# Filler products from the constant tile of ones, scores of the first two batches in more banks, loads and three engines' orders changed

## The chip, the cores and the metric

The kernel runs on one core of a Trainium2 chip. The metric is the time of one execution on the device in microseconds (us), as the median of several runs; one more execution was taken with the hardware profiler, and the rows below come from that one. The names of engines: PE is TensorE (matrix products), DVE is VectorE, ACT is ScalarE, POOL is GpSimd, SP only issues transfers.

## What is computed

Two cross-attention layers over the same context, 8 batches, 256 queries of 128 features, 512 context rows of 64 features. Cut to what matters:

```python
# layer 0
q, k, v = x @ Wq + bq, ctx @ Wk + bk, ctx @ Wv + bv
w = softmax(q @ k.T / sqrt(128), axis=1)   # over the 256 queries
x = layernorm(w @ v + x) * gamma + beta
# layer 1
Q, K, V = x @ Wq1 + bq1, ctx @ Wk1 + bk1, ctx @ Wv1 + bv1
w = softmax(Q @ K.T / sqrt(128), axis=-1)  # over the 512 context rows
x = x + (w @ V) @ Wo + bo
```

## The kernel before

Each batch goes through a chain of steps, and each engine has one program written out by hand: a loop over `i` that, in every turn, takes a step of several batches in different stages (`mm_s0(i)` beside `mm_rT(i - 1)` beside `mm_s1(i - 5)` and so on). Engines meet by semaphores only, and each engine runs its program strictly in order, so a step that waits holds everything behind it on that engine.

Layer 0 for one batch: `mm_g0` multiplies the queries by a folded weight (`W0`); the result is split into a rounded part (`round_g0`, ACT, `g0_hh`) and a rest (`low_g0`, DVE, `g0_lq`), and `repeat_g0` (ACT) copies the rounded part to the upper 64 partitions. The context is split in the same way: `round_cT_h1` (DVE) and `round_cT_hl` (ACT, or DVE for batch 0) round it into `cT_h1` and `cT_hl`, and `low_cT` (POOL) subtracts. Batches 6 and 7 get their rounded context by casting DMAs that POOL issues. `mm_s0(b, h)` makes the scores of half `h` (two chunks of 128 context rows by 256 queries) in the buffer `S0`, which has two banks, one for each half. `max0` (DVE) takes the maximum over a half, `exp0` (ACT) the exponential and its sum, `invert_z0` (DVE) the inverse of the sum, `divide_ctx` (POOL) applies it to the context rows, `mm_rT` and `mm_y` (PE) make the attended result, with `copy_rT` (DVE) between them. Batch 0 alone is done in plain float32 without the split. `add_x`, `variance` (DVE), `invert_std` (POOL) and `norm` (half 0 on DVE, half 1 on ACT) are the layernorm.

Layer 1 follows five turns of the loop later: `mm_ynT`, `copy_ynT`, `mm_g1`, the same split (`repeat_g1` on DVE), `mm_s1` into `S1`, `max1`, `exp1`, transposes `mm_w1T` and their copies, `mm_r1T`, `mm_out`, `write_out`. `prepare_products`, `prepare_values` and `prepare_bias` (PE) fold the weights of layer 1 once, in the unused parts of `S1`; `scale_weights`, `scale_bias`, `add_bias_rows` (DVE) and `copy_weights` (ACT) take them out.

`mm_s0(b, h)` waits for `w0_ready[h]` of batch `b - 1`: the exponentials of the batch before must have left the bank. Ahead of the first load's arrival PE runs filler products on a tile `warm` that DVE has set to zero. All loads stand in SP's queue, in the order in which they are written, except the first context, which ACT issues.

Of the kernel before, what the change touches and what calls it, by code (L numbers as in the profile page):

```python
# [55 lines left out]
WARM = (10, 3, 1)  # L56
# [3 lines left out]
LOADS = [(0, 1), (1, 2), (2, 3), (3, 4), (4, 6), (6, 8)]  # L60


def build(nc, xT, xr, ctxT, ctx, packA, packB, wv0, residual, out):
    es = ExitStack()
    with es:
# [23 lines left out]
        warm = sb("warm", [P, T], mybir.dt.bfloat16)  # L89
# [66 lines left out]
        pwarm = S0[:, 2]  # L156

# [24 lines left out]
        warm_ready = sem("warm_ready")  # L182
# [9 lines left out]
        g0_mm, g0_h, g0_l, g0_ready = sem("g0_mm"), sem("g0_h"), sem("g0_l"), sem("g0_ready")  # L192
        s0_mm, nmax0_ready, w0_ready = two("s0_mm"), two("nmax0_ready"), two("w0_ready")
# [22 lines left out]
        @block.sync  # L216
        def _(sp):
            sp.dma_start(pa[:, :], packA).then_inc(pa_in, 16)
            sp.dma_start(xT_sb[:, 0:T], xT[:, 0:T]).then_inc(x_in[0], 16)


            def load_scores(n):
                lo, hi = LOADS[n]
                sp.dma_start(xT_sb[:, lo * T:hi * T], xT[:, lo * T:hi * T]).then_inc(x_in[n], 16)
                sp.dma_start(ctxT_sb[0:L, lo * M:hi * M], ctxT[:, lo * M:hi * M]).then_inc(cT_in[n], 16)

            def load_values(n):
# [22 lines left out]
            sp.dma_start(out[B - 1, P:T], o_sb[:, 1, 1]).then_inc(stored[1], 16)  # L250
            sp.wait_ge(stored[0], 16 * B // 2)
            sp.wait_ge(stored[1], 16 * B // 2)
            sp.wait_ge(stored_last, 16)

        @block.gpsimd
        def _(pool):
# [69 lines left out]
            for i in range(-4, B + 5):  # L326
                if_batch(divide_ctx, i, 0)
                if_batch(invert_std, i - 2)
                if_batch(divide_ctx, i, 1)
                if_batch(residual1, i - 4)  # L330
                if_batch(low_cT, i + 2)
                if i == 1:
                    pool.wait_ge(res_in, 16)
                    pool.tensor_tensor(shift_bc[:, :], res_sb[:, 1], res_sb[:, 2], ALU.add).then_inc(shift_bc_ready, 1)
                if i == 2:
                    cast_cT_h1(5)
                if i == 3:
                    cast_cT_hl(5)

        @block.tensor  # L340
        def _(pe):
            t = nc.tensor

            def keep_busy(products, place):

                for _ in range(products):
                    t.matmul(place, warm[:, 0:P], warm[:, :], start=True, stop=True)  # L347

            pe.wait_ge(warm_ready, 1)
# [36 lines left out]
            def mm_s0(b, h):  # L386
                if b >= 1:
                    pe.wait_ge(w0_ready[h], b)
                if b < FP:
                    pe.wait_ge(g0_f_ready, b + 1)  # L390
                    pe.wait_ge(cT_in[load_of(b)], 16)
                    if b == 0:
                        pe.wait_ge(bias_rows, 1)
                    for c in range(2 * h, 2 * h + 2):
                        last = t.matmul(S0[:, c], ctxT_sb[:, b * M + c * P:b * M + (c + 1) * P], g0_f[:, :], start=True, stop=True)
                    last.then_inc(s0_mm[h], 1)
# [6 lines left out]
                pe.wait_ge(cT_ready, b + 1)  # L403
                if b < EARLY:
                    pe.wait_ge(cT_ra, b)
                    pe.wait_ge(cT_r1, b + 1)
                else:
                    pe.wait_ge(cT_hl_cast[load_of(b)], 16)
                    pe.wait_ge(cT_h1_cast[load_of(b)], 16)
                for c in range(2 * h, 2 * h + 2):  # L410
                    t.matmul(S0[:, c], cT_hl[:, b, c * P:(c + 1) * P], g0_hh[:, b % 2], start=True, stop=False)  # L411
                    last = t.matmul(S0[:, c], cT_h1[:, b, c * P:(c + 1) * P], g0_lq[:, b % 2], start=False, stop=True)  # L412
                last.then_inc(s0_mm[h], 1)
# [20 lines left out]
            def mm_s1(b, n):  # L434
                pe.wait_ge(g1_ready, b + 1)
                if b == 0:
                    pe.wait_ge(prep_act, 3)
                    pe.wait_ge(prep_dve, ADDED)
                if b < FP:
                    pe.wait_ge(cT_ready, b + 1)  # L440
# [106 lines left out]
            for i in range(-1, B + 5):  # L547
# [16 lines left out]
                if i == 2:  # L564
                    prepare_products()
# [10 lines left out]
                if_batch(mm_w1T, i - 5, 1)  # L576
                if i == 3:
                    prepare_bias()
# [8 lines left out]
        def _(act):  # L587
# [25 lines left out]
            def exp0(b, h):  # L613

                act.wait_ge(nmax0_ready[h], b + 1)
                if b >= 2:
                    act.wait_ge(rT_mm[h], b - 1)
                    act.wait_ge(rz0_ready[h], b - 1)
                a.activation(w0[:, b % 2, 2 * h], S0[:, 2 * h], ACT.Exp, bias=nmax0[:, b % 2, 2 * h:2 * h + 1],  # L619
                             accum_out=z0[:, b % 2, 2 * h:2 * h + 1])  # L620
                a.activation(w0[:, b % 2, 2 * h + 1], S0[:, 2 * h + 1], ACT.Exp, bias=nmax0[:, b % 2, 2 * h + 1:2 * h + 2],  # L621
                             accum_out=z0[:, b % 2, 2 * h + 1:2 * h + 2]).then_inc(w0_ready[h], 1)

# [63 lines left out]
            for i in range(-3, B + 4):  # L687
                if_batch(norm, i - 2, 1)
                if i == 2:
                    copy_weights()  # L690
                if_batch(round_g0, i + 3)
                if i == -2:
                    round_cT_hl(1)
                    repeat_g0(1)
                if_batch(copy_r1T, i - 5)
                if_batch(copy_w1T, i - 4)
                if_batch(copy_ynT, i - 2)
                if_batch(exp0, i + 2, 0)
# [14 lines left out]
        def _(dve):  # L713
# [3 lines left out]
            v.memset(warm[:, :], 0.0).then_inc(warm_ready, 1)  # L717
# [146 lines left out]
            for i in range(-1, B + 6):  # L864
                if_batch(repeat_g1, i - 6)
                if_batch(variance, i - 4)
# [7 lines left out]
                if_batch(invert_z0, i - 2, 1)  # L874
# [12 lines left out]
                if_batch(max0, i - 1, 1)  # L887
# [63 lines left out]
```

## Time before, and how the profile is read

| | |
|---|---|
| median of 3 runs | 77.89 us (77.45 to 81.54) |
| the profiled execution | 78.09 us |
| its span, first to last instruction | 76.2 us |
| PE, DVE, ACT, POOL busy | 93%, 80%, 73%, 57% of the span |
| clock of TensorE granted | 1.00 |

So 1.89 us of the profiled execution lie outside of the span, and it is 0.20 us above the median. The rows say for each instruction when it started (us from the start of the span), how long it took, which line of the kernel it comes from, and, in square brackets, how long its engine stood idle before it and what ended that. A busy share is a mean over stages with different limits, so the text goes by stretches.

### The profile page before, as it was taken

Reading aid. Unit: us, or ns where it says so; the run is one execution under the profiler, and the core shown is the slowest. Engines: PE = TensorE matmul, PEld = TensorE weight load, DVE = VectorE, ACT = ScalarE, POOL = GpSimd, SP = SyncE. Lnnn points to the kernel's source line nnn. Section 1 sums busy time; section 2 is a strip of 40 time slices with the busy share of each in tenths; the row PEclk is TensorE's granted clock in tenths of the full one; section 3 lists DMA queues with packets and bytes.
Section 4 is the critical chain, followed back from the end, with each engine's and each line's share of the span. In section 5 each row is a group of like instructions: output and inputs, shape, how many; then the busy total and the mean of one; then the engine's idle time right before and its main releaser. Section 6 shows DMA issues by size and latency. Waiting matters only on the chain.

```text
span 76.2 us, 1721 instructions
## 1 busy us (share of the span) xinstructions
PE 70.7 (93%) x434; PEld 51.7 (68%) x434; DVE 60.8 (80%) x180; ACT 55.7 (73%) x161; POOL 43.7 (57%) x84
## 2 busy tenths in 40 slices
PE   4999789999989969999999999999999989999970
PEld 3757474978758638688569947856976758486940
DVE  4456868599988899999968995976988988797640
ACT  3316899999999967999995987475278694939420
POOL 5938339386998949967964745652830890510200
DMA  0798889999934040000000020020002020100222
GB/s 11 241 256 243 223 245 311 181 266 182 322 101 131 0 138 4 0 0 0 0 0 9 0 69 0 0 69 4 0 14 63 0 73 0 46 23 0 77 69 69
DMA packets 5943, 6.55 MB, mean 86 GB/s; under 512 B 621, under 2 KB 4526, under 8 KB 5934
## 3 DMA queue, kind: packets, MB, share of 16 engines
q1 hardware_dynamic: 5550, 5.72, 28.5%
q0 software_dynamic: 160, 0.52, 2.3%
q10 hardware_dynamic: 224, 0.20, 0.8%
q8 instruction: 4, 0.07, 0.4%
q14 instruction: 5, 0.04, 0.2%
HBM read 5.39 MB, written 1.05 MB: 85 GB/s over the span
## 4 chain that ended last, share of the span: by engine, by line
PE 66%; ACT 16%; DVE 8%; issue 6%; DVEq 0%; ACTq 0%
PE WT L459 10%; PE WT L511 10%; PE bank L477 8%; PE S L445 5%; PE S L446 5%; PE S L347 4%; PE bank L432 4%; ACT w L621 4%; ACT w L619 4%; PE bank L535 4%; ACT g_hh L611 3%; PE bank L382 3%; PE WT L523 3%; ACT cT_hl L659 3%; DVE nmax L759 3%
## 5 line engine op out<-in xcount | busy, mean ns | idle before, releaser
L511 PE MATMUL WT<-w,ctxz 128*65 128x256 f32 x64 | 15.3, 381 | 0.0
L511 PEld LDWEIGHTS WT<-w,ctxz 128*65 128x65 f32 x64 | 8.4, 137 | 5.2 <-issue 1.2
L759 DVE TENSOR_REDUCE nmax<-S 128x2 f32<-128x512 f32 x16 | 10.9, 682 | 1.0 <-PE S L412 0.8
L273 POOL TENSOR_TENSOR ctxz<-ctx_sb,rz 128x130 f32<-128x130 f32 x16 | 7.2, 449 | 7.4 <-DVE rz L766 7.2
L639 ACT ACTIVATE w<-S,nmax 128x512 f32<-128x512 f32 x16 | 11.0, 687 | 0.2 <-DVE nmax L792 0.2
L792 DVE TENSOR_REDUCE nmax<-S 128x1 f32<-128x512 f32 x16 | 10.8, 677 | 0.2 <-PE S L446 0.2
L264 POOL TENSOR_TENSOR cT_hl<-ctxT_sb,cT_h 64x512 fp32r<-64x512 f32 x8 | 10.1, 1264 | 1.6 <-DVE cT_h L843 1.6
L646 ACT ACTIVATE w1T<-WT 128x512 f32<-128x512 f32 x8 | 4.8, 597 | 8.3 <-PE WT L459 8.3
L302 POOL TENSOR_TENSOR x1b<-x1g,bias_bc 128x256 f32<-128x256 f32 x8 | 5.8, 726 | 7.8 <-DVE o_sb L815 7.5
L459 PE MATMUL WT<-ident,w 128*128 128x128 f32 x64 | 9.7, 276 | 0.0
L411 PE MATMUL S<-g_hh,cT_hl 128*128 128x256 f32 x28 | 8.7, 332 | 1.0 <-ACT w L621 0.7
L459 PEld LDWEIGHTS WT<-ident,w 128*128 128x128 f32 x64 | 7.5, 140 | 3.1 <-issue 1.8
L619 ACT ACTIVATE w<-S,nmax 128x256 f32<-128x256 f32 x16 | 7.5, 471 | 0.5 <-DVE nmax L759 0.2
L445 PE MATMUL S<-cT_hl,g_hh 128*128 128x512 f32 x16 | 7.8, 489 | 0.0
L621 ACT ACTIVATE w<-S,nmax 128x256 f32<-128x256 f32 x16 | 7.5, 470 | 0.0
L412 PE MATMUL S<-g_lq,cT_h 97*128 97x256 f32 x28 | 7.3, 282 | 0.0
L411 PEld LDWEIGHTS S<-g_hh,cT_hl 128*128 128x128 f32 x28 | 5.3, 190 | 2.3 <-ACT w L621 1.9
L477 PE MATMUL bank<-w1T,ctx_sb 128*64 128x256 f32 x48 | 6.5, 391 | 0.3 <-issue 0.3
L446 PE MATMUL S<-cT_h,g_lq 97*128 97x512 f32 x16 | 6.4, 398 | 0.0
L283 POOL TENSOR_SCALAR var_eps<-mv 128x2 f32<-128x2 f32 x8 | 1.6, 197 | 7.9 <-DVE mv L777 7.8
L805 DVE COPY w1T<-WT 128x512 f32<-128x512 f32 x8 | 5.4, 677 | 0.8 <-PE WT L459 0.8
L298 POOL TENSOR_TENSOR x1g<-yn,res_sb 128x256 f32<-128x256 f32 x8 | 5.9, 735 | 0.0
(99 smaller groups left out, 165.0 us busy)
## 6 DMA issues: line engine op xcount, KB each, us to landing
out<-o_sb SPq DMA_DIRECT2D x7, 128.0 KB, 1.8
ctx_sb<-in_ctx SPq DMA_DIRECT2D x4, 130.0 KB, 4.0
ctx_sb<-in_ctx SPq DMA_DIRECT2D x2, 260.0 KB, 8.8
xT_sb<-in_xT SPq DMA_DIRECT2D x4, 128.0 KB, 3.6
x_sb<-in_xr SPq DMA_DIRECT2D x4, 128.0 KB, 4.0
xT_sb<-in_xT SPq DMA_DIRECT2D x2, 256.0 KB, 6.8
ctxT_sb<-in_ctxT SPq DMA_DIRECT2D x2, 256.0 KB, 7.8
x_sb<-in_xr SPq DMA_DIRECT2D x2, 256.0 KB, 8.9
```

The source lines that it names most:

```text
L264: pool.tensor_tensor(cT_hl[0:L, b], ctxT_sb[0:L, b * M:(b + 1) * M], cT_h1[0:L, b].bitcast(F32), ALU.subtract).then_inc(cT_ready, 1)
L411: t.matmul(S0[:, c], cT_hl[:, b, c * P:(c + 1) * P], g0_hh[:, b % 2], start=True, stop=False)
L445: t.matmul(S1[:, n], g1_hh[:, b % 2, n * P:(n + 1) * P], cT_hl[:, b], start=True, stop=False)
L446: t.matmul(S1[:, n], g1_lq[:, b % 2, n * P:(n + 1) * P], cT_h1[:, b], start=False, stop=True).then_inc(s1_mm[n], 1)
L459: last = t.transpose(WT[:, n, c], w1[:, b % 2, n, c * P:(c + 1) * P], ident[:, :])
L477: last = t.matmul((R1T_5 if b == 5 else R1T)[half], ctx_sb[:, b, c, 0:L], w1T[:, b % 2, c], start=(c < 2), stop=(c >= 2))
L511: last = t.matmul(RT, ctxz[:, b % 2, c], w0[:, b % 2, c], start=(c == 0), stop=(c == NM - 1))
L619: a.activation(w0[:, b % 2, 2 * h], S0[:, 2 * h], ACT.Exp, bias=nmax0[:, b % 2, 2 * h:2 * h + 1], accum_out=z0[:, b % 2, 2 * h:2 * h + 1])
L621: a.activation(w0[:, b % 2, 2 * h + 1], S0[:, 2 * h + 1], ACT.Exp, bias=nmax0[:, b % 2, 2 * h + 1:2 * h + 2], accum_out=z0[:, b % 2, 2 * h ...
L639: a.activation(w1[:, b % 2, n], S1[:, n], ACT.Exp, bias=nmax1[:, b % 2, n:n + 1], accum_out=z1[:, b % 2, n:n + 1]).then_inc(w1_ready[n], 1)
L759: v.tensor_reduce(nmax0[:, b % 2, 2 * h:2 * h + 2], S0[:, 2 * h:2 * h + 2], AX.X, ALU.max, negate=True).then_inc(nmax0_ready[h], 1)
L792: v.tensor_reduce(nmax1[:, b % 2, n:n + 1], S1[:, n], AX.X, ALU.max, negate=True).then_inc(nmax1_ready[n], 1)
```

## The change

The filler products read a tile of ones that the program holds anyway; the tile `warm`, its memset and its semaphore go, and there are 11 products in the first stretch instead of 10. The four chunks of batch 0's scores go to four banks (two of `S0`, two of `WT`), each with its own semaphore, maximum and exponential; batch 1's scores go to `S1`. The wait of `mm_s0` on the batch before therefore falls away for batch 1, and batch 2 waits for batch 0. The products that prepare layer 1 (which share `S1`) move behind `mm_rT` of the third turn and wait for batch 1's exponentials; what takes them out of the bank moves a turn or half a turn later. Loads of batches 4 and 5 are split, and scores come ahead of values in SP's queue. On DVE `norm` moves ahead of `variance` and `copy_rT`, the rounding of batch 3's context comes from ACT, and `add_bias_rows` goes earlier; on POOL `low_cT` goes ahead of `residual1`, and batch 1's ahead of batch 0's; on ACT the first roundings are reordered.

```diff
-WARM = (10, 3, 1)
+WARM = (11, 3, 1)
-LOADS = [(0, 1), (1, 2), (2, 3), (3, 4), (4, 6), (6, 8)]
+LOADS = [(0, 1), (1, 2), (2, 3), (3, 4), (4, 5), (5, 6), (6, 8)]
...
+        S0_0 = [S0A[:, 0:T], bank4[:, 0:T], S0B[:, 0:T], bank5[:, 0:T]]
+        S0_1 = [S1[:, c // 2, (c % 2) * T:(c % 2 + 1) * T] for c in range(NM)]
+
+        def s0_chunk(b, c):
+
+            return S0_0[c] if b == 0 else S0_1[c] if b == 1 else S0[:, c]
...
             load_scores(1)
-            load_values(0)
             load_scores(2)
+            load_context(0)
             sp.dma_start(wv0_sb[:, :], wv0).then_inc(small_in, 16)
-            load_values(1)
+            load_scores(3)
+            load_context(1)
+            load_x(0)
             sp.dma_start(pb[:, :], packB).then_inc(pb_in, 16)
...
-            pe.wait_ge(warm_ready, 1)
...
             def prepare_products():
+                pe.wait_ge(w0_ready[1], 2)
...
             def mm_s0(b, h):
-                if b >= 1:
+                if b == 2:
+                    pe.wait_ge(w0_ready[0], 1)
+                    pe.wait_ge(w0_ready[1], 1)
+                if b >= 3:
                     pe.wait_ge(w0_ready[h], b)
...
+                    for c, done in ((2 * h, s0_first[h]), (2 * h + 1, s0_mm[h])):
+                        t.matmul(s0_chunk(0, c), ctxT_sb[:, c * P:(c + 1) * P], g0_f[:, :], start=True, stop=True).then_inc(done, 1)
...
-                if i == 2:
-                    prepare_products()
                 if i == 3:
                     prepare_values()
                 if_batch(mm_y, i - 2)
...
                 if_batch(mm_w1T, i - 5, 1)
+                if i == 2:
+                    prepare_products()
...
+            def max0_0(h, second):
+
+                c = 2 * h + second
+                dve.wait_ge((s0_first[h], s0_mm[h])[second], 1)
+                v.tensor_reduce(nmax0[:, 0, c:c + 1], s0_chunk(0, c), AX.X, ALU.max,
+                                negate=True).then_inc((nmax0_first[h], nmax0_ready[h])[second], 1)
...
                 if_batch(repeat_g1, i - 6)
+                if_batch(norm, i - 5, 0)
                 if_batch(variance, i - 4)
...
-                if_batch(norm, i - 5, 0)
                 if_batch(invert_z1, i - 7)
-                if_batch(max0, i - 1, 0)
+                if i == 3:
+                    round_cT_hl(3)
```

On ACT, from the first layer-0 weight product of batch 0 to the exponentials of batch 1 (`cT_hl` is a rounding of context, `g0_hh` from a bank is `round_g0`, `g0_hh` from `g0_hh` is `repeat_g0`, `w0,z0` an exponential), before:

```order
L609 ACTIVATE g0_f<-bank7,bg 65x256
L611 ACTIVATE g0_hh<-bank6,bg_high,high_g 97x256
L659 ACTIVATE cT_hl<-ctxT_sb 64x512
L663 ACTIVATE g0_hh<-g0_hh 64x256
L619 ACTIVATE w0,z0<-S0,nmax0 128x256
L621 ACTIVATE w0,z0<-S0,nmax0 128x256
L619 ACTIVATE w0,z0<-S0,nmax0 128x256
L621 ACTIVATE w0,z0<-S0,nmax0 128x256
L659 ACTIVATE cT_hl<-ctxT_sb 64x512
L611 ACTIVATE g0_hh<-bank7,bg_high,high_g 97x256
```

The same place on ACT in the changed kernel:

```order
L637 ACTIVATE g0_f<-bank7,bg 65x256
L695 ACTIVATE cT_hl<-ctxT_sb 64x512
L639 ACTIVATE g0_hh<-bank6,bg_high,high_g 97x256
L656 ACTIVATE w0,z0<-S0,nmax0 128x256
L699 ACTIVATE g0_hh<-g0_hh 64x256
L656 ACTIVATE w0,z0<-WT,nmax0 128x256
L656 ACTIVATE w0,z0<-S0,nmax0 128x256
L656 ACTIVATE w0,z0<-WT,nmax0 128x256
L639 ACTIVATE g0_hh<-bank7,bg_high,high_g 97x256
L695 ACTIVATE cT_hl<-ctxT_sb 64x512
```

Batch 0's first exponential now stands ahead of `repeat_g0` of batch 1, and the rounding of batch 2's context behind `round_g0`.

On DVE, from the cast of batch 3's context to the sums of batch 0, before:

```order
L843 CAST cT_h1<-ctxT_sb 64x512
L849 COPY rT<-WT 65x256
L759 TENSOR_REDUCE nmax0<-S0 128x2
L766 RECIPROCAL rz0<-z0 128x2
L747 SCALAR_TENSOR_TENSOR g0_lq<-bank7,bg,g0_hh 97x256
L731 TENSOR_TENSOR bq1b<-S1,pb 128x1
L732 TENSOR_SCALAR W1<-S1,pb 128x97
L759 TENSOR_REDUCE nmax0<-S0 128x2
L786 TENSOR_TENSOR y<-WT,x_sb 128x256
```

The same place on DVE in the changed kernel:

```order
L898 CAST cT_h1<-ctxT_sb 64x512
L904 COPY rT<-WT 65x256
L894 CAST cT_hl<-ctxT_sb 64x512
L807 TENSOR_REDUCE nmax0<-S0 128x2
L821 RECIPROCAL rz0<-z0 128x2
L794 SCALAR_TENSOR_TENSOR g0_lq<-bank7,bg,g0_hh 97x256
L807 TENSOR_REDUCE nmax0<-S0 128x2
L841 TENSOR_TENSOR y<-WT,x_sb 128x256
```

A second cast stands ahead of batch 2's maximum, and the two steps on layer 1's weights have left.

On DVE, five turns in, where batch 1 is normalized (`yn`), before:

```order
L853 CAST g1_hh<-g1_hh 64x256
L774 BN_STATS stats<-y 128x6 x2
L777 BN_AGGR mv<-stats 128x2 x2
L849 COPY rT<-WT 65x256
L834 TENSOR_SCALAR yn<-y,mv,rstd 128x128
L759 TENSOR_REDUCE nmax0<-S0 128x2
```

The same place on DVE in the changed kernel:

```order
L908 CAST g1_hh<-g1_hh 64x256
L889 TENSOR_SCALAR yn<-y,mv,rstd 128x128
L829 BN_STATS stats<-y 128x6 x2
L832 BN_AGGR mv<-stats 128x2 x2
L904 COPY rT<-WT 65x256
L807 TENSOR_REDUCE nmax0<-S0 128x2
```

`yn` is now ahead of the statistics of batch 2 and the copy `rT`, in every turn.

## Rows read from the trace of the kernel before

**Rows 1.** The page: busy time of PE, share, instructions.

```profile
PE 70.7 (93%) x434; PEld 51.7 (68%) x434; DVE 60.8 (80%) x180; ACT 55.7 (73%) x161; POOL 43.7 (57%) x84
```

**Rows 2.** Busy time by stretch: length, PE, PEld, DVE, ACT, POOL, granted clock, DMA.

```profile
13.94:22.00 8.06, 7.88 (x51) 6.37 (x50) 7.11 (x27) 7.71 (x25) 6.12 (x11) 1.00 0.98 228
14.59:28.93 14.34, 13.43 (x80) 10.07 (x79) 12.78 (x46) 12.86 (x40) 11.62 (x23) 1.00 0.63 159
28.93:73.80 44.87, 44.55 (x299) 32.61 (x298) 38.32 (x112) 33.44 (x96) 23.52 (x47) 1.00 0.07 22
8.57:27.33 18.76, 17.62 (x104) 13.21 (x103) 15.59 (x51) 18.19 (x58) 13.30 (x24) 1.00 0.76 192
```

**Rows 3.** The chain of waits from 28 us on: start, length on the chain, what.

```profile
30.08 0.12 PE S L411
...
30.56 0.43 PE bank L432 x2
30.99 1.73 PE WT L511 x8
...
34.60 0.23 PE S L445
...
35.06 0.22 PE bank L425 x2
...
35.76 0.44 PE WT L523 x4
```

**Rows 4.** The timeline of ACT, batches 0 to 3: start, length, instruction.

```profile
8.57 0.47 ACT L619 ACTIVATE w<-S,nmax 128x256 f32<-128x256 f32 x1 [0.23 <-DVE nmax L759]
...
10.29 0.21 ACT L621 ACTIVATION_READ_ACCUMULATOR w<-S,nmax 128x1 f32 x1
10.52 0.63 ACT L659 ACTIVATE cT_hl<-ctxT_sb 64x512 fp32r<-64x512 f32 x1
...
14.82 0.56 ACT L611 ACTIVATE g_hh<-bank,bg_high,high_g 97x256 fp32r<-97x256 f32 x1
```

**Rows 5.** The timeline of PE, from the filler products to batch 0's `mm_y`.

```profile
1.05 2.32 PE L347 MATMUL S<-warm 128*128 128x256 bf16 x10 [1.05 <-DVE warm L717]
3.16 0.69 PE L354 MATMUL S<-pa 128*128 128x97 f32 x2
...
6.56 2.11 PE L395 MATMUL S<-g_f,ctxT_sb 65*128 65x256 f32 x8
...
9.64 0.38 PE L411 MATMUL S<-g_hh,cT_hl 128*128 128x256 f32 x1 [0.54 <-ACT w L621]
...
14.31 0.44 PE L363 MATMUL S<-pb 128*128 128x97 f32 x2
...
14.59 0.64 PE L523 MATMUL WT<-wv_sb,rT 65*128 65x128 f32 x4
```

**Rows 6.** The timeline of DVE and POOL, the first casts and subtraction.

```profile
4.90 0.42 DVE L843 CAST cT_h<-ctxT_sb 64x512 fp32r<-64x512 f32 x1
...
5.47 1.26 POOL L264 TENSOR_TENSOR cT_hl<-ctxT_sb,cT_h 64x512 fp32r<-64x512 f32 x1 [1.21 <-DVE cT_h L843]
...
5.93 1.07 DVE L843 CAST cT_h<-ctxT_sb 64x512 fp32r<-64x512 f32 x1 [0.61 <-DMA ctxT_sb<-in_ctxT]
```

**Rows 7.** The timeline from 22 us on: DVE's copy and maximum, ACT, PE.

```profile
22.00 0.42 DVE L849 COPY rT<-WT 65x256 f32<-65x256 f32 x1 [0.21 <-issue]
...
28.19 0.33 DVE L834 TENSOR_SCALAR yn<-y,mv,rstd 128x128 f32<-128x128 f32 x1
28.44 0.68 DVE L759 TENSOR_REDUCE nmax<-S 128x2 f32<-128x512 f32 x1
28.58 0.44 PE L425 MATMUL bank<-ident,yn 128*128 128x128 f32 x2 [0.64 <-DVE yn L834]
...
32.28 0.41 ACT L663 ACTIVATE g_hh<-g_hh 64x256 fp32r<-64x256 f32 x1
...
32.91 0.36 PE L411 MATMUL S<-g_hh,cT_hl 128*128 128x256 f32 x1
```

More of the change, by code:

```diff
@@ L192, in build @@
         g0_mm, g0_h, g0_l, g0_ready = sem("g0_mm"), sem("g0_h"), sem("g0_l"), sem("g0_ready")
+        s0_first, nmax0_first = two("s0_first"), two("nmax0_first")
         s0_mm, nmax0_ready, w0_ready = two("s0_mm"), two("nmax0_ready"), two("w0_ready")
@@ L325, in _ @@
             pool.wait_ge(bias_rows_late, 2)
-            for i in range(-4, B + 5):
+            low_cT(1)
+            low_cT(0)
+            for i in range(0, B + 5):
                 if_batch(divide_ctx, i, 0)
@@ L342, in _ @@
             t = nc.tensor
+            ones = nc.const_aps.tensor(1.0, [P, T], mybir.dt.bfloat16)
             def keep_busy(products, place):
                 for _ in range(products):
-                    t.matmul(place, warm[:, 0:P], warm[:, :], start=True, stop=True)
-            pe.wait_ge(warm_ready, 1)
+                    t.matmul(place, ones[:, 0:P], ones, start=True, stop=True)
             keep_busy(WARM[0], pwarm)
@@ L386, in mm_s0 @@
             def mm_s0(b, h):
-                if b >= 1:
+                if b == 2:
+                    pe.wait_ge(w0_ready[0], 1)
+                    pe.wait_ge(w0_ready[1], 1)
+                if b >= 3:
                     pe.wait_ge(w0_ready[h], b)
-                if b < FP:
+                if b == 0:
                     pe.wait_ge(g0_f_ready, b + 1)
                     pe.wait_ge(cT_in[load_of(b)], 16)
[L392 to L396, printed above, removed]
+                    pe.wait_ge(bias_rows, 1)
+                    for c, done in ((2 * h, s0_first[h]), (2 * h + 1, s0_mm[h])):
+                        t.matmul(s0_chunk(0, c), ctxT_sb[:, c * P:(c + 1) * P], g0_f[:, :], start=True, stop=True).then_inc(done, 1)
                     return
@@ L410, in mm_s0 @@
                 for c in range(2 * h, 2 * h + 2):
-                    t.matmul(S0[:, c], cT_hl[:, b, c * P:(c + 1) * P], g0_hh[:, b % 2], start=True, stop=False)
-                    last = t.matmul(S0[:, c], cT_h1[:, b, c * P:(c + 1) * P], g0_lq[:, b % 2], start=False, stop=True)
+                    t.matmul(s0_chunk(b, c), cT_hl[:, b, c * P:(c + 1) * P], g0_hh[:, b % 2], start=True, stop=False)
+                    last = t.matmul(s0_chunk(b, c), cT_h1[:, b, c * P:(c + 1) * P], g0_lq[:, b % 2], start=False, stop=True)
                 last.then_inc(s0_mm[h], 1)
@@ L436, in mm_s1 @@
                 if b == 0:
+                    pe.wait_ge(prep_dve, PREPARED)
+                if b == 0 and n == 0:
                     pe.wait_ge(prep_act, 3)
@@ L618, in exp0, with exp0_0 @@
                     act.wait_ge(rz0_ready[h], b - 1)
-                a.activation(w0[:, b % 2, 2 * h], S0[:, 2 * h], ACT.Exp, bias=nmax0[:, b % 2, 2 * h:2 * h + 1],
+                a.activation(w0[:, b % 2, 2 * h], s0_chunk(b, 2 * h), ACT.Exp, bias=nmax0[:, b % 2, 2 * h:2 * h + 1],
                              accum_out=z0[:, b % 2, 2 * h:2 * h + 1])
-                a.activation(w0[:, b % 2, 2 * h + 1], S0[:, 2 * h + 1], ACT.Exp, bias=nmax0[:, b % 2, 2 * h + 1:2 * h + 2],
+                a.activation(w0[:, b % 2, 2 * h + 1], s0_chunk(b, 2 * h + 1), ACT.Exp, bias=nmax0[:, b % 2, 2 * h + 1:2 * h + 2],
                              accum_out=z0[:, b % 2, 2 * h + 1:2 * h + 2]).then_inc(w0_ready[h], 1)
+            def exp0_0(c):
+                h, second = c // 2, c % 2
+                act.wait_ge((nmax0_first[h], nmax0_ready[h])[second], 1)
+                last = a.activation(w0[:, 0, c], s0_chunk(0, c), ACT.Exp, bias=nmax0[:, 0, c:c + 1], accum_out=z0[:, 0, c:c + 1])
+                if second:
+                    last.then_inc(w0_ready[h], 1)
             def round_g1(b):
@@ L689, in _ @@
                 if i == 2:
+                    round_cT_hl(5)
+                if i == 3:
                     copy_weights()
+                if i == -2:
+                    round_cT_hl(1)
                 if_batch(round_g0, i + 3)
                 if i == -2:
-                    round_cT_hl(1)
+                    exp0_0(0)
                     repeat_g0(1)
+                    exp0_0(1)
+                    exp0_0(2)
+                    exp0_0(3)
+                if i == -1:
+                    round_cT_hl(2)
+                    repeat_g0(2)
                 if_batch(copy_r1T, i - 5)
```

82 lines of the change are left out of this document (52 added, 30 removed).

## The prediction

> **What bounds the kernel now.** The page comes first: PE is busy 93% of the span [rows 1], a mean over unlike stages. The busy time by stretch separates them [rows 2]. From 28.93 us, where PE begins the second `mm_s1` product of batch 0, to 73.80 PE is busy 44.55 of 44.87 us, and there the chain of waits runs along PE without a break [rows 3]. In this second part the kernel ends when PE has worked off its list; the only way to an earlier end is to begin the list earlier. Ahead of it, from 8.57 to 27.33, ACT is busy 18.19 of 18.76 us (97%) while DVE has 15.59 and PE waits again and again [rows 2]. So the first part is set by ACT, with DVE close behind, and the question is how much earlier PE arrives at the point that is now at 28.93, and whether it keeps this.
>
> How PE's list is priced: by the steps on the chain, which have no overlap in them [rows 3]: a score product of layer 0 0.12 (four in a half: 0.48), a `mm_rT` pair of halves 1.73, `mm_y` 0.44, `mm_g0` and `mm_g1` 0.43, a layer-1 score twice 0.23 (the row of L445; L446 takes the same), `mm_ynT` 0.22.
>
> **The change, part by part.** *Filler.* The 10 products start at 1.05, on DVE's memset, and last 2.32 us (0.23 each); the first real product starts at 3.16 [rows 5]. Without the memset they can start up to 0.2 us sooner, and the eleventh takes that back; what follows waits for the loads. I take 0; between -0.1 and +0.2.
>
> *Loads.* The first ones (weights, queries and context of batches 0 and 1) keep their places; the others move by one or two places in a queue whose contents are used many us later. The only waits on a load are the first ones, such as the 0.61 us of DVE's cast for batch 1 [rows 6], and they stay. 0.
>
> *Score banks.* Now batch 1's scores wait 0.54 us for batch 0's exponentials and begin at 9.64 [rows 5]. In the changed kernel the first wait left is `repeat_g0(1)`. Batch 0's four score products run from 6.56 for 2.11 us [rows 5], so chunk 0 is there at about 7.4. Its maximum, over 256 values, has no row; a maximum over 512 takes 0.68 [rows 7], so it lies between 0.34 and 0.68, and I take 0.42, near the half, since most of the length is its elements. ACT can then begin at 7.85 instead of 8.57 [rows 4]. But `repeat_g0(1)` (0.41 [rows 7], 0.44 with what follows) now stands between its exponentials, and a sum read out alone costs some 0.1 more. Four exponentials went from 8.57 to 10.50 = 1.93 [rows 4]; 7.85 + 1.93 + 0.44 + 0.11 = 10.33, so ACT is only 0.17 ahead. Next on ACT come `round_g0(2)` 0.57, the rounding 0.64, the copy 0.44 (the rows with the gap to the next), and 1.93 for batch 1's exponentials: batch 1 is through at 13.92, and its first half at 13.02.
>
> *The rounding of batch 3 leaves ACT* (0.63 [rows 4]). `round_g0(3)` can start at 13.92, against 14.82 [rows 4]: ACT is 0.90 ahead. DVE takes the cast on (0.42 [rows 6]).
>
> *`mm_y(0)`, the point from which I count.* DVE waits for batch 1's first half (13.02), inverts, casts (0.42) and copies `rT`: done at 13.85. PE starts `mm_y(0)` at 13.87 instead of 14.59 [rows 5]: **0.72 gained**.
>
> *The preparing products* stood ahead of `mm_y(0)` and now stand behind it: the larger starts at 14.31 and `mm_y` follows it at 14.59 [rows 5]; with the small one ahead of it I take 0.42, now on PE's list between 13.87 and the end point: **0.42 lost**. Their new wait (batch 1's exponentials, 13.92) is over long before.
>
> *PE's own waits.* From 14.59 to 28.93 are 14.34 us [rows 2]. The list in it is three `mm_y` (1.32), six halves of scores (2.88), three `mm_rT` (5.19), three `mm_g0` (1.29), one `mm_g1` (0.43), one layer-1 score (0.46), two `mm_ynT` (0.44) and the products of `prepare_values` and `prepare_bias`, estimated at 0.53 together from the 0.42 of the other two: 12.54. So PE waited 1.80. The largest single piece is that for `yn` of batch 1, with 0.64 us of idle PE ahead of 28.58 [rows 7]: DVE makes it behind two statistics and a copy. With `norm` moved ahead of these, that wait and the smaller one for batch 0 go; the rest were waits for ACT, which is now 0.90 ahead. **1.80 gained**, if nothing new comes.
>
> *Two new waits.* First DVE. Its list from the maximum of batch 2 to the copy `rT(2)` was busy 7.11 us between 13.94 and 22.00 [rows 2]. It now starts at 14.08 (the second cast is ahead of it) and holds `yn(0)` too, 0.33 [rows 7]. There is one more thing: batch 1's cast, which began at 5.93 during POOL's subtraction (5.47 to 6.73), took 1.07 instead of 0.42 and ended 0.27 after POOL had [rows 6]. In the changed kernel the casts of batches 4 and 5 would start at 16.2 and 20.4, during subtractions that end near 16.6 and 20.8; ending 0.27 later, they are held by 0.24 and 0.36, 0.6 together. So `rT(2)` starts at 14.08 + 7.11 + 0.33 + 0.6 = 22.12, which is no earlier than the 22.00 now [rows 7], and is there at 22.54. PE would be at `mm_y(2)` at 22.15 by its list: **0.40 lost**.
>
> The Trainium skill (SBUF — State Buffer, section Who interferes with whom) says that a VectorE cast in its two-port mode and a GpSimd instruction exclude each other, the later one standing still until the earlier ends. The row of 5.93 agrees, 0.65 us over its like; by the rule the change, which gives DVE one more cast and shifts it against POOL, would be dearer where both meet, and without the rule the sum would be 0.4 better.
>
> Second ACT. PE reaches the second layer-1 score of batch 0 1.70 earlier (0.72 - 0.42 + 1.80 - 0.40), and `mm_s0(6, 0)` at 31.21 instead of 32.91. This step needs ACT's copy of 32.28 to 32.69 [rows 7]. ACT's exponentials ahead of it hang on DVE's maximum of batch 5, now at 28.44 [rows 7]. DVE goes from `rT(2)` to it in 6.44 us, of which 0.42 were `yn(0)` (now ahead) and about 0.5 waits: 22.12 + 5.52 = 27.64, 0.8 ahead; ACT's own slack gives 0.2 more. The copy comes at 31.66: **0.45 lost**, between 0 (ACT keeps its lead) and 0.9 (all of DVE's lag arrives).
>
> *Sum:* 0.72 - 0.42 + 1.80 - 0.40 - 0.45 = 1.25 us gained at `mm_s0(6, 0)`. Behind it PE was the bound and stays it; the moved steps on DVE and POOL there only go earlier against what needs them. 78.09 - 1.25 = 76.84 for the profiled execution, which was 0.20 above the median: **76.6 us**.
>
> **The rivals.** *PE keeps nearly all.* If the casts miss the subtractions and ACT keeps up, both new waits are gone: 1.25 + 0.85 = 2.1; with half of them 1.7. That gives 75.8 to 76.2. For it: DVE stood idle 8.06 - 7.11 = 0.95 us in the first row of [rows 2], so it has room; against it: DVE starts its list no earlier than before.
>
> *ACT stays the bound.* With 97% busy [rows 2], the order may not matter, and the first part shrinks only by what ACT is rid of, the 0.63 of one rounding [rows 4]: 78.09 - 0.63 - 0.20 = 77.3. For it: ACT's own lead was 0.17 until that step. Against it: the waits for `yn` were DVE's order, not ACT's load.
>
> *Slower: DVE is held by POOL.* If besides the two casts counted four more of DVE's steps between SBUF tiles (the cast of batch 3, two `yn`, the copy of `g1`) each fall into a POOL step and cost 0.65 [rows 6], 2.6 us are added to an engine without room: 78.09 - 1.25 + 2.6 - 0.20 = 79.2. It turns to a loss from two such steps on. For it: POOL is busy 11.62 of the 14.34 us from 14.59 on [rows 2]. Against it: most of its steps are short, and the `yn` of 28.19, in the same stretch, took only 0.33 [rows 7].
>
> *It does not do what it says:* the waits on the banks were covered, and new waits eat the rest: 77.9.
>
> **How the numbers follow.** Forecast 0.45, PE keeps nearly all 0.25, ACT the bound 0.20, slower 0.05, nothing 0.05. The forecast's own range is from 0.8 (DVE's whole lag) to 1.6 gained: 76.3 to 77.1. The range for 8 in 10 leaves out the slower case, most of nothing and the ends: 75.7 to 77.6. About 2% (1.6 us, 76.3) is what a measurement of this kernel can tell from no change. Faster by more than that: 0.25 plus 0.05 of the forecast; slower 0.04; within 0.66.
>
> **What would show it.** In the changed profile `mm_y(0)` starts near 13.9, batch 1's scores near 9.0; the casts of batches 4 and 5 take over 0.6; PE waits for `rT` once, near 22.3, and not for `yn`; the second layer-1 score of batch 0 starts near 27.2; there is a wait ahead of `mm_s0(6, 0)`, near 31.7; and from there PE is unbroken, ending near 72.5. I am wrong if PE waits behind 33 us, if the early start is not reached, or if DVE's casts run at 0.42 throughout.

## The result, and the profile after

| | before | after |
|---|---|---|
| median | 77.86 us (77.27 to 81.54, 11 runs) | 77.23 us (76.97 to 77.64, 11 runs) |
| the profiled execution | 78.09 us | 76.97 us |
| its span | 76.2 us | 75.1 us |

The ratio is 0.9943, 95% interval 0.992 to 0.9966: about 0.44 us gained, where 1.25 were forecast. (One run of before, at 81.54, was disturbed and is left out of the ratio.) The time is inside the range, the gain is not what the sum says.

The profiled executions differ by 1.12 us, but 0.60 of that is their beginning. The first score product (the beginning of the steps compared below) starts at 6.56 before [rows 5] and here at 5.96:

```profile
0.77 2.51 PE L368 MATMUL S<-const-bfloat16-1.0 128*128 128x256 bf16 x11 [0.77 <-PEq L1010]
...
5.96 0.70 PE L419 MATMUL S<-g_f,ctxT_sb 65*128 65x256 f32 x2
```

The kernel of before with only a late line of DVE's order changed (`b7_norm_first` below) starts it at 6.01 in its profile, and the other kernels with the short filler between 5.72 and 6.53. It lies in PE's first products: the second `mm_g0` took 1.06 us before (5.71) and 0.65 here (5.34), but 1.17 in `f1` (5.36), which has the filler of the change. So a spread of that size can't be put down to the change, and from here on all starts are counted **from the first score product**; that leaves 66.27 - 65.77 = 0.50 us gained at the last product, which agrees with the medians. (This zero is good to some 0.1 us: from it to the next `mm_g0` 1.95 us pass before, and between 1.72 and 1.83 in the others.)

The busy time by stretch, changed kernel (length, PE, PEld, DVE, ACT, POOL, clock, DMA), beside [rows 2]:

```profile
13.94:22.00 8.06, 8.00 (x49) 6.15 (x47) 8.06 (x29) 7.36 (x23) 6.73 (x14) 1.00 1.01 254
14.59:28.93 14.34, 14.11 (x86) 11.26 (x85) 14.18 (x47) 13.55 (x44) 12.12 (x26) 1.00 0.62 166
28.93:73.80 44.87, 42.79 (x287) 30.86 (x285) 37.48 (x108) 31.72 (x91) 22.34 (x44) 1.00 0.08 24
8.57:27.33 18.76, 17.91 (x106) 13.59 (x105) 17.27 (x57) 17.34 (x57) 13.89 (x28) 1.00 0.81 210
```

DVE now has no gap at all from 13.94 to 22.00 (7.11 of 8.06 before), and 14.18 of 14.34 in the second row (12.78 before); ACT fell from 18.19 to 17.34 in the last. DVE has taken ACT's place; its busy time counts the time in which a step stands held. The timeline of DVE shows what fills it, beside the casts of [rows 6] and the steps of [rows 7]:

```profile
15.51 1.10 DVE L898 CAST cT_h<-ctxT_sb 64x512 fp32r<-64x512 f32 x1
...
19.82 0.85 DVE L898 CAST cT_h<-ctxT_sb 64x512 fp32r<-64x512 f32 x1
...
30.95 0.64 DVE L889 TENSOR_SCALAR yn<-y,mv,rstd 128x128 f32<-128x128 f32 x1
...
32.12 0.40 DVE L904 COPY rT<-WT 65x256 f32<-65x256 f32 x1
...
61.09 0.74 DVE L908 CAST g_hh<-g_hh 64x256 fp32r<-64x256 f32 x1
```

And POOL at the same moments:

```profile
14.65 1.26 POOL L281 TENSOR_TENSOR cT_hl<-ctxT_sb,cT_h 64x512 fp32r<-64x512 f32 x1
15.88 0.45 POOL L353 TENSOR_TENSOR shift_bc<-res_sb 128x128 f32<-128x128 f32 x1
...
19.10 1.26 POOL L281 TENSOR_TENSOR cT_hl<-ctxT_sb,cT_h 64x512 fp32r<-64x512 f32 x1
...
30.62 0.89 POOL L319 TENSOR_TENSOR x1b<-x1g,bias_bc 128x256 f32<-128x256 f32 x1
...
60.95 0.73 POOL L315 TENSOR_TENSOR x1g<-yn,res_sb 128x256 f32<-128x256 f32 x1
```

Each of the four long steps on DVE (the copy `rT` has its usual length and is shown for its place) starts inside a step of POOL and ends just behind it: the first cast only 0.28 us behind POOL's second step in a row. The waits of PE, changed kernel:

```profile
12.02 0.36 PE L437 MATMUL S<-g_hh,cT_hl 128*128 128x256 f32 x1 [0.48 <-POOL cT_hl L281]
13.02 0.71 PE L551 MATMUL WT<-wv_sb,rT 65*128 65x128 f32 x4
...
22.18 0.71 PE L551 MATMUL WT<-wv_sb,rT 65*128 65x128 f32 x4 [0.23 <-DVE rT L904]
26.75 0.38 PE L451 MATMUL bank<-ident,yn 128*128 128x128 f32 x2
...
30.96 0.36 PE L437 MATMUL S<-g_hh,cT_hl 128*128 128x256 f32 x1
...
32.67 0.63 PE L487 MATMUL WT<-ident,w 128*128 128x128 f32 x4 [0.56 <-DVE rT L904]
...
60.14 1.08 PE L505 MATMUL bank<-w1T,ctx_sb 128*64 128x256 f32 x8 [0.31 <-DVE o_sb L870]
```

The wait for `yn` ahead of `mm_ynT(1)` (26.75) is gone, as forecast. `mm_s0(6, 0)` starts at 30.96 - 5.96 = 25.00, against 32.91 - 6.56 = 26.35: 1.35 us of lead, where the sum had 1.25. And then, at 32.67, PE stands still for the copy of `rT`, batch 4, and half of the lead goes. The chain of waits of the changed kernel around that place (start, length, what):

```profile
29.13 0.68 DVE nmax L807
...
30.95 0.64 DVE yn L889
31.59 0.40 DVE stats L829 x2
31.99 0.07 DVE mv L832
...
32.12 0.41 DVE rT L904
...
32.67 0.63 PE WT L487 x4
```

In [rows 3] the chain ran along PE here; now it runs along DVE until 32.53. The transposes of the first half, `mm_w1T(0, 0)`, share a bank with `mm_rT`, so they wait for the copy of batch 4; and on DVE that copy now stands behind `yn`.

There was no slack at this place before either. The timelines of DVE and PE, kernel before:

```profile
33.42 0.40 DVE L849 COPY rT<-WT 65x256 f32<-65x256 f32 x1
...
33.97 0.63 PE L459 MATMUL WT<-ident,w 128*128 128x128 f32 x4
```

The copy ended at 33.82, and the transposes began 0.15 us behind it, as they do here (32.52, 32.67). PE's own list brought it there at 33.91 (`mm_g0` from 33.48, 0.43 on the chain), so it waited at most 0.06, and no row marks that.

### The profile page after: what moved, and what is told of

Its sections match the earlier page's. It is cut to its first block, busy times and chain, and to the rows that moved or that the text cites. A ratio compares the mean times of both kernels' runs of the same rounds, so it can differ in the third digit from the quotient of the medians.

```text
span 75.1 us, 1728 instructions
## 1 busy us (share of the span) xinstructions
PE 69.5 (93%) x435; PEld 51.0 (68%) x435; DVE 61.3 (82%) x182; ACT 55.2 (74%) x160; POOL 43.3 (58%) x84
## 3 DMA queue, kind: packets, MB, share of 16 engines
q1 hardware_dynamic: 6062, 5.72, 28.9%
HBM read 5.39 MB, written 1.05 MB: 86 GB/s over the span
## 4 chain that ended last, share of the span: by engine, by line
PE 50%; DVE 27%; issue 8%; ACT 6%; DMA 5%; SPq 1%; DVEq 0%; ACTq 0%
PE WT L487 8%; PE WT L539 7%; PE bank L505 5%; DVE nmax L807 5%; DMA xT_sb<-in_xT 5%; PE S L473 4%; PE S L474 4%; PE bank L458 3%; PE bank L563 3%; DVE cT_h L898 3%; DVE stats L829 3%; PE WT L551 2%; DVE g_lq L799 2%; DVE yn L889 2%; PE bank L403 2%
## 5 line engine op out<-in xcount | busy, mean ns | idle before, releaser
L807 DVE TENSOR_REDUCE nmax<-S 128x2 f32<-128x512 f32 x14 | 9.5, 682 | 0.5 <-PE S L438 0.4
L647 ACT ACTIVATE w<-S,nmax 128x256 f32<-128x256 f32 x14 | 6.6, 474 | 0.9 <-DVE nmax L807 0.6
L649 ACT ACTIVATE w<-S,nmax 128x256 f32<-128x256 f32 x14 | 6.6, 470 | 0.0
```

What stands on the lines that cost most here:

```text
L807: v.tensor_reduce(nmax0[:, b % 2, 2 * h:2 * h + 2], scores, AX.X, ALU.max, negate=True).then_inc(nmax0_ready[h], 1)
```

## Experiments

Twelve kernels, in three groups of four, each group on one chip; ratios are to the kernel before in the same group (the changed kernel's is that of the result). One table for all but the two with a long filler, from the profiles, counted from the first score product: the start of DVE's copy `rT` of batch 4 (before: 33.42 - 6.56 = 26.86), the start of the last product (before: 72.83 - 6.56 = 66.27), and what each is ahead of before.

| kernel | copy `rT(4)`, ahead | last product, ahead | ratio, interval |
|---|---|---|---|
| `b7_norm_first` | 27.09, -0.23 | 66.74, -0.47 | 1.0069 (1.0042 to 1.0095) |
| `f1_filler_only` | 26.68, 0.18 | 66.11, 0.16 | 0.9993 (0.9966 to 1.0021) |
| changed kernel | 26.16, 0.70 | 65.77, 0.50 | 0.9943 (0.992 to 0.9966) |
| `i4_batch1_waits` | 26.24, 0.62 | 65.89, 0.38 | 0.9954 (0.9926 to 0.9981) |
| `f4_copy_first_once` | 25.45, 1.41 | 65.67, 0.60 | 0.9913 (0.9885 to 0.9941) |
| `g1_cast_earlier` | 26.01, 0.85 | 65.65, 0.62 | 0.9923 (0.9894 to 0.9952) |
| `h_round3_on_act` | 25.79, 1.07 | 65.41, 0.86 | 0.9908 (0.9875 to 0.9942) |
| `a5_norm_late` | 26.04, 0.82 | 65.49, 0.78 | 0.9876 (0.9832 to 0.992) |
| `i1_norm_late_round3_act` | 25.65, 1.21 | 65.08, 1.19 | 0.9816 (0.9777 to 0.9854) |
| `i2_norm_late_cast_earlier` | 25.67, 1.19 | 65.10, 1.17 | 0.9844 (0.9804 to 0.9883) |
| `i3_all_three` | 25.28, 1.58 | 64.69, 1.58 | 0.9776 (0.9743 to 0.9809) |

Read the two "ahead" columns against each other: what DVE is ahead at this one copy is what the end keeps, to 0.04 us where `norm` stands in its old place (`a5`, `i1` to `i3`, `f1`), and 0.20 to 0.24 less where it stands in front in every turn. The exception is `f4`, which moved the copy alone. That it is the copy which releases PE, in every kernel, shows in the next start: the transposes begin 0.14 or 0.15 us behind its end in all of them. The times agree with the last column to 0.25 us.

**`f1_filler_only`**: the kernel before with the filler of the change.

```diff
-WARM = (10, 3, 1)
+WARM = (11, 3, 1)
...
-                    t.matmul(place, warm[:, 0:P], warm[:, :], start=True, stop=True)
-
-            pe.wait_ge(warm_ready, 1)
+                    t.matmul(place, ones[:, 0:P], ones, start=True, stop=True)
...
-            v.memset(warm[:, :], 0.0).then_inc(warm_ready, 1)
```

> The kernel before with the filler change alone (11 products on the constant tile of ones, no memset). The forecast took this at 0. Theory 'clock': products that begin 0.28 us sooner let PE reach its full speed sooner in more executions, so this is 0.15 to 0.35 us faster than the kernel before and its times spread less than the 1.1 us of before (77.3 to 78.4). Rival 'no effect': within 0.1 us, with the same spread.

77.54 us beside 77.67; 0.9993 (0.9966 to 1.0021). The filler alone brings nothing that shows, and the sum had it at nothing.

**`f2_before_long_filler` and `f3_after_long_filler`**: both kernels with `WARM = (60, 3, 1)`.

> The kernel before with 60 filler products ahead instead of 10, so that PE is at full speed and all early loads have landed when the real work starts; the start is some 6 to 7 us later. Only the difference to its partner (the changed kernel with 60 products) counts, and the spread: theory 'clock' expects the spread of times to shrink well below 1 us. Its profile shows what each step of the fill costs without the slow stretch.

> The changed kernel with 60 filler products ahead. Theory 'clock': 0.6 of the 1.12 us between the two profiled executions come from PE's earlier full speed and not from the change, so this is 0.4 to 0.6 us below its partner. Rival 'own gain': the change itself is worth the 1.1 us, so this is 1.0 to 1.3 us below its partner. In both, PE waits ahead of the transposes of batch 0's first half for the copy of batch 4.

83.03 us (1.0691, 1.0648 to 1.0734) and 82.34 us (1.0612, 1.0574 to 1.0651). They are 0.69 us apart, of which 0.28 are the filler's own start (1.05 before [rows 5], 0.77 after). From the first score product to the last they differ by 0.10 only (66.17 and 66.07). With the beginning taken out PE is 1.26 us ahead at the second layer-1 score, and only 0.29 at the transposes, where it stands still as in the changed kernel (PE's timeline of `f3`; in `f2` no wait is marked there):

```profile
37.84 0.63 PE L487 MATMUL WT<-ident,w 128*128 128x128 f32 x4 [0.84 <-DVE rT L904]
```

So the place of the loss does not hang on the beginning. Why the two kernels end closer than usual shows in DVE's timeline of `f3`:

```profile
35.52 0.87 DVE L908 CAST g_hh<-g_hh 64x256 fp32r<-64x256 f32 x1
```

This cast stands ahead of the copy `rT(4)`. It was held by a step of POOL here; in the changed kernel's profile it took 0.29. The copy is 0.28 later than there (26.44 for 26.16), and the end 0.30. The times of `f2` and `f3` spread by 0.85 and 1.36 us, so the shrinking spread of the theory 'clock' did not come, and 0.69 us lie between its 0.4 to 0.6 and the 1.0 to 1.3 of its rival: this pair does not decide between them.

**`f4_copy_first_once`**: the changed kernel with the copy of batch 4 alone ahead of `norm` and `variance`.

```diff
             for i in range(-1, B + 6):
                 if_batch(repeat_g1, i - 6)
+                if i == 7:
+                    copy_rT(4)
                 if_batch(norm, i - 5, 0)
                 if_batch(variance, i - 4)
...
-                if_batch(copy_rT, i - 3)
+                if i != 7:
+                    if_batch(copy_rT, i - 3)
```

> The changed kernel with one step moved: in the turn in which DVE normalizes batch 2, the copy of batch 4's attended result goes ahead of the normalization and the statistics. Theory 'copy': PE's wait ahead of the transposes of batch 0's first half (0.65 us in the changed kernel) goes, and the kernel ends 0.4 to 0.65 us earlier than the changed one, about 76.7. Rival 'DVE is full': the next step of DVE's list is late instead, and the gain is under 0.2 us.

76.94 us, 0.9913 (0.9885 to 0.9941). No wait is marked ahead of the transposes any more, and 0.71 us more lead stands at the copy, but only 0.10 more at the end: PE now waits a few steps later, at `mm_y(4)`; by the order in the code it is for DVE's copy of the transposes (33.73 to 34.41), which the profile doesn't name (PE's timeline of `f4`):

```profile
34.51 0.68 PE L551 MATMUL WT<-wv_sb,rT 65*128 65x128 f32 x4 [0.32 <-issue]
```

Taking one step out of DVE's line handed most of the wait to the next. That fits a full engine better than one that is badly ordered at one point, but it is not settled by this run alone: by the times `f4` is 0.23 us faster than the changed kernel, between the two expectations and with intervals that overlap, and in its profile the cast of `g1` was held as in `f3` (30.94, 0.87).

**`b7_norm_first`** and **`a5_norm_late`**: `norm` moved alone, in both directions: into the kernel before, and out of the changed kernel.

```diff
                 if_batch(repeat_g1, i - 6)
+                if_batch(norm, i - 5, 0)
                 if_batch(variance, i - 4)
...
                 if_batch(copy_rT, i - 3)
-                if_batch(norm, i - 5, 0)
```

> The kernel before with the normalization on DVE alone moved ahead of the statistics and the copy. Forecast's theory: PE's waits for it go, 0.6 to 1.2 us faster than the kernel before. Theory 'DVE is full': PE is earlier at the second layer-1 score of batch 0 and waits ahead of the transposes instead; within 0.3 us of the kernel before.

> The changed kernel with the normalization on DVE back behind the statistics and the copy, in every turn. Forecast's theory: the waits for it on PE return (0.97 and 0.26 in the kernel before) and the end is 0.8 to 1.2 us later. Theory 'DVE is full': the lead that the move gives at the second layer-1 score of batch 0 is mostly given back at the transposes anyway, since the copy of batch 4 is later by it; so the end is within 0.3 us of the changed kernel.

78.06 us beside 77.60, 1.0069 (1.0042 to 1.0095); and 76.66, 0.9876 (0.9832 to 0.992). The move that carried the largest single piece of my sum makes either kernel slower: by about 0.5 us in the times, by 0.47 and 0.28 in the traces. The forecast's theory has the sign wrong; 'DVE is full' has the place, but its "within 0.3 us" was too small. In `b7` the wait for `yn` does go, and the second layer-1 score is 1.09 us ahead (21.28 after the first score product, before 28.93 - 6.56 = 22.37). A few steps later all of it is spent. The timeline of PE in `b7`:

```profile
32.24 0.36 PE L411 MATMUL S<-g_hh,cT_hl 128*128 128x256 f32 x1 [0.53 <-ACT g_hh L663]
...
33.64 0.63 PE L459 MATMUL WT<-ident,w 128*128 128x128 f32 x4 [0.24 <-DVE rT L849]
```

POOL in `b7`, the subtraction of batch 6:

```profile
30.77 1.26 POOL L264 TENSOR_TENSOR cT_hl<-ctxT_sb,cT_h 64x512 fp32r<-64x512 f32 x1
```

DVE in `b7`, the casts of `g1`:

```profile
31.43 0.76 DVE L853 CAST g_hh<-g_hh 64x256 fp32r<-64x256 f32 x1
...
62.09 0.75 DVE L853 CAST g_hh<-g_hh 64x256 fp32r<-64x256 f32 x1
```

The first row of PE puts the wait down to ACT's copy, but that ended at 31.66; POOL's subtraction of batch 6 ends at 32.03, and `mm_s0(6, 0)` needs it. It stands behind the `residual1` steps in the old order of POOL; the change moved it ahead, and there (28.59 to 29.85) it holds nobody. The second row is the copy `rT(4)` again. The last row of DVE, at 62 us, is the other 0.2 us. With `norm` in front the statistics of batch 7 come 0.3 us later, so POOL's steps that hang on them do too, and then DVE's cast of `g1` falls deeper into one of them. In the kernel before this cast is shorter (DVE's timeline):

```profile
62.36 0.57 DVE L853 CAST g_hh<-g_hh 64x256 fp32r<-64x256 f32 x1
```

And in `a5`:

```profile
60.75 0.58 DVE L908 CAST g_hh<-g_hh 64x256 fp32r<-64x256 f32 x1
```

It takes 0.74 or 0.75 in all six kernels of the table with `norm` in front, and 0.57 or 0.58 in before, `f1`, `a5` and `i1` to `i3`.

**`g1_cast_earlier`**: the casts of batches 4 and 5 ahead of `invert_z0`, where POOL is in other steps.

```diff
+                if i in (3, 4):
+                    round_cT_h1(i + 1)
                 if i > 2:
                     if_batch(invert_z0, i - 2, 1)
...
-                if i < 5:
+                if i < 3:
                     if_early(round_cT_h1, i + 1)
```

> The changed kernel with the casts of batches 4 and 5 on DVE moved ahead of the inversion that releases POOL's next steps, so that they run before POOL's subtraction and not during it. Theory 'held casts': they take 0.40 instead of 1.10 and 0.85 us, DVE's list is about 1 us earlier by the time batch 4 is copied, PE's wait ahead of the transposes of batch 0's first half (0.65) falls under 0.2, and the end is 0.3 to 0.6 us earlier than the changed kernel. Rival 'another is next': ACT or POOL, which also gets its inverted sums 0.3 later, holds PE instead, gain under 0.15 us.

77.06 us, 0.9923 (0.9894 to 0.9952). PE is 0.43 us further ahead at `mm_s0(6, 0)` (24.57), but the next meeting with POOL takes most of it: the cast of `g1` at 30.61 lasts 0.85 instead of 0.29, the copy `rT(4)` is only 0.15 earlier, and the end 0.12. That is the size of the rival, "under 0.15 us".

**`h_round3_on_act`**: batch 3's rounding back on ACT.

```diff
-                if i == 3:
-                    round_cT_hl(3)
```

(on DVE; on ACT the same step comes in behind batch 1's exponentials, and PE's waits on it are changed to match)

> The changed kernel with the rounding of batch 3's context back on ACT. Forecast's theory 'ACT bounds': ACT gets 0.63 us more and everything behind is later, 0.3 to 0.6 us slower than the changed kernel. Rival 'DVE is full': DVE has 0.42 us less to do, and the end is 0.0 to 0.4 us earlier than the changed kernel.

76.88 us, 0.9908 (0.9875 to 0.9942); 0.36 us earlier than the changed kernel at the end by the traces, 0.27 by the times, whose intervals overlap. The 0.42 us leave DVE, and the cast of batch 4 is no longer held, because POOL is through with the subtraction when it starts (DVE's timeline of `h`):

```profile
15.66 0.40 DVE L897 CAST cT_h<-ctxT_sb 64x512 fp32r<-64x512 f32 x1
```

With the step back on ACT the kernel is no slower: DVE is the fuller engine.

**`i1`, `i2`, `i3`**: `norm` back with the rounding on ACT, with the earlier casts, and with both (the diffs above together).

> The changed kernel with two of its moves undone: the norm on DVE is back behind the statistics and the copy, and batch 3's rounding is back on ACT. Each alone came out below the changed kernel, at 0.9876 and 0.9908 of the kernel before against 0.9943. If DVE is the engine that sets the end of the first part and both moves cost DVE time at different places, the gains add: 0.9876 - (0.9943 - 0.9908) = 0.984, about 76.4 us beside 77.6. If both undo the same wait (the copy of rT ahead of the transposes of batch 0, which waited 0.55 us in the one and not at all in the other), the second is worth nothing: 0.987 to 0.989. If ACT is what sets the pace, giving it the rounding back makes it slower than the norm move alone undone: above 0.990.

> The changed kernel with the norm back in its place and the casts of batches 4 and 5 moved ahead of the inversion, so that they meet other steps of POOL. If the held casts (1.10 and 0.85 us in the changed kernel) are DVE time that the end pays for, this is 0.3 to 0.6 us below the kernel with the norm back alone: 0.981 to 0.984. If the casts are held only for as long as DVE would have waited anyway, no difference: 0.986 to 0.989.

> Norm back, batch 3's rounding on ACT, and the casts earlier. If DVE is the bound and the three add: 0.979 to 0.982, about 76.1 us. If PE's list is all that is left once the wait ahead of the transposes is gone, it equals the kernel with the norm back alone: 0.986 to 0.989.

76.25, 76.63 and 76.01 us. The gains add: `i3` is at 0.9776 (0.9743 to 0.9809) of before, 1.7 us, and it beats the changed kernel in the traces by 65.77 - 64.69 = 1.08. `i1` and `i3` lie clear of "the second is worth nothing"; `i2` alone, with 0.9804 to 0.9883, does not, and only its trace (0.39 ahead of `a5` at the end) speaks for it. In `i3` no cast of the context is held any more; the cast of `g1` at 29.77 still is (DVE's timeline):

```profile
13.45 0.41 DVE L897 CAST cT_h<-ctxT_sb 64x512 fp32r<-64x512 f32 x1
...
17.48 0.41 DVE L897 CAST cT_h<-ctxT_sb 64x512 fp32r<-64x512 f32 x1
...
29.77 0.78 DVE L907 CAST g_hh<-g_hh 64x256 fp32r<-64x256 f32 x1
...
31.20 0.40 DVE L903 COPY rT<-WT 65x256 f32<-65x256 f32 x1
```

The waits that PE's timeline of `i3` marks from its first score product on; the second is one that the kernel before has too:

```profile
11.98 0.35 PE L434 MATMUL S<-g_hh,cT_hl 128*128 128x256 f32 x1 [0.48 <-POOL cT_hl L281]
...
59.19 1.08 PE L502 MATMUL bank<-w1T,ctx_sb 128*64 128x256 f32 x8 [0.28 <-issue]
```

At the transposes no wait is marked, but they begin at 31.74, again 0.14 us behind the copy, where PE's own list would have brought it at 31.46 (`mm_g0` from 31.03, and 0.43). DVE still sets this place.

**`i4_batch1_waits`**: the changed kernel with the wait of batch 1's scores on batch 0's exponentials put back.

```diff
+                if b == 1:
+                    pe.wait_ge(w0_ready[h], 1)
```

> The changed kernel with one wait put back: batch 1's scores wait for batch 0's exponentials, as they did before, although they have banks of their own. This takes away what the banks give to PE and leaves all orders. The prediction's sum has ACT as the engine that sets the first part, only 0.17 us ahead by then, and batch 1's exponentials behind batch 0's in any case: the scores come about 1 us later but their maximum and their exponentials little, so 0.1 to 0.4 us slower than the changed kernel, 0.996 to 0.999. If the banks are where the gain comes from, all of the 0.72 us at the first output product goes and the kernel is no faster than the one before: 1.000 to 1.005. If DVE is what sets the pace and has work to do while it waits, nothing: 0.993 to 0.995.

77.36 us, 0.9954 (0.9926 to 0.9981), not to be told from the changed kernel by time. In its trace batch 1's scores start 0.59 later (8.68 - 5.85 = 2.83, changed kernel 8.20 - 5.96 = 2.24; PE's timeline of `i4`):

```profile
8.68 0.38 PE L439 MATMUL S<-g_hh,cT_hl 128*128 128x256 f32 x1 [0.41 <-ACT w L658]
```

`mm_y(0)` is 0.36 later, the copy `rT(4)` 0.08, the end 0.12. Batch 1's banks of its own matter little: ACT's and DVE's lists behind them swallow the lead. Batch 0's four banks, the loads, and the new orders on ACT and POOL were not tried alone.

## Why the prediction failed

**Right.** The filler brings nothing that shows (`f1`); the loads were not tried alone, but no wait on them is left beyond the first ones. `mm_y(0)` comes earlier by 0.97 (forecast 0.72). The wait for `yn` goes; PE waits for `rT` ahead of 22.18, 16.22 after the first score product (forecast 22.54 - 6.56 = 15.98). The casts of batches 4 and 5 run into POOL's subtraction.

**Right by luck.** At `mm_s0(6, 0)` the sum's total holds, 1.35 for 1.25, but its terms don't. `mm_y(0)` brought 0.25 more than forecast. From there to the second layer-1 score (26.93 - 5.96 = 20.97, before 22.37) the lead grew to 1.40 only, and not to 1.70: 13.91 us passed, so by the prediction's own list (12.54, and 0.42 for the preparing products) PE still waited 0.95 where the sum left it 0.40. That is 0.55 short. And 0.40 of the 0.45 on ACT did not come. The three errors cancel to 0.10.

**Mis-sized on the way there.** The two held casts cost 0.68 + 0.43 = 1.11 us over 0.42 each, not 0.6: the first one was held through POOL's next step too. Here the Trainium skill (SBUF — State Buffer, section Who interferes with whom) says that whoever issues first has the shared port pair for the whole instruction and the other is blocked. The rows agree in both directions: POOL's step of 30.62, which met a cast of DVE that ran its usual 0.29, took 0.89 instead of 0.73, and `yn` behind it, which came second, 0.64 instead of 0.33. (That cast starts 0.01 us behind POOL's step by the profile, too little to tell who issued first.) A wait that I had not listed, 0.48 us on POOL's subtraction ahead of batch 2's scores, stands at 12.02. And the wait of 0.45 on ACT at `mm_s0(6, 0)` did not come: `b7` shows that POOL's subtraction was behind that place, and the change moves it away.

**The step that failed** is the sentence "Behind it PE was the bound and stays it; the moved steps on DVE and POOL there only go earlier against what needs them." PE was on the chain of waits there before [rows 3], but with at most 0.06 us between its list and DVE's at the copy `rT(4)`, and not without a break to the end: it has 0.28 us of idle PE ahead of 61.41. And that copy did not go earlier against what needs it: `norm` was moved ahead of it. PE stood still there for 0.56 us, and its lead fell from 1.35 to 0.70. I had the number: DVE 0.8 us ahead at batch 5's maximum. Measured it is 28.44 - 6.56 - (26.89 - 5.96) = 0.95. I used it for one wait, on ACT, and let PE's larger lead stand from there on. Carried one step further on DVE's own line, to the copy that 0.33 us of `yn` now stand ahead of, it gives 0.8 - 0.33 = 0.5; measured 0.70 at the copy, and 0.50 at the end after the cast at 61 us.

**The rivals.** "ACT stays the bound" has the time (77.3) but not the cause: ACT fell to 17.34 of 18.76 us, and giving it 0.63 us back makes the kernel faster (`h`, `i1`). "PE keeps nearly all" did not come: the lead of the changed kernel was not above 1.40 at any step compared here. "It does not do what it says" has new waits that eat part of the gain, not all of it. "DVE is held by POOL" has the mechanism, in 1.74 us of held steps ((1.10 - 0.42) + (0.85 - 0.42) + (0.64 - 0.33) + (0.74 - 0.57) + 0.15 for the `yn` at 20.60, which took 0.48), but not the sign: the kernel before had 0.46 of that as well (`yn` at 22.35 took 0.50, the cast of `g1` at 32.19 took 0.58), besides the 0.65 on batch 1's cast [rows 6], which runs free in the changed kernel (5.79, 0.42), and the rest was paid out of the lead.

## What to carry to other kernels

A lead won on one engine lasts only until the first step that needs the other engine's list, so after summing what PE gains, sum the same stretch for the next fullest engine and take the smaller lead, at each step where they meet. Moving a step ahead because one consumer waits for it puts it ahead of another step's consumer: on a full engine that only changes who waits. And of two engines that exclude each other, place the long steps by the other's timetable; here moving two casts by a few steps gave 0.39 us in the traces where `norm` stood late (`a5` to `i2`, `i1` to `i3`), and 0.12 where it stood in front (`g1`).

## What was not expected of the hardware

A cast that VectorE had begun behind one GpSimd step was still held through the next one (15.51 to 16.61, with GpSimd's steps at 14.65 to 15.91 and 15.88 to 16.33); it took 1.10 in `f3`, `f4`, `a5` and `i4` too. And a near tie went either way: the cast of `g1` ahead of the copy `rT(4)` and a step of POOL start within 0.02 us of each other in six profiles; in the changed kernel, `h` and `i4` the cast took 0.29 and POOL's step 0.87 to 0.89, in `f3`, `f4` and `g1` the cast 0.85 to 0.87 and POOL's step 0.73. The beginning of the work varied more than the whole effect measured here: the first score product started at 6.56 and 6.01 in two kernels with the head of before, and between 5.72 and 6.53 in the nine with the head of the change; comparing profiles by their spans alone would have given 1.1 us for a change worth 0.44.
